# Order of issue on the DMA queue of a fused attention kernel: stack copies ahead of the text values' trip through DRAM

**Profile.** How to read it: one execution, slowest core, us unless ns; L and a number is a source line. 1 busy time by engine, 2 the same in 40 slices (tenths; PEclk the granted TensorE clock), 3 DMA queues, 4 the chain that set the end, 5 groups by cost and what they waited for, 6 DMA issues and landing times.

```text
span 835.4 us, 18057 instructions
## 1 busy us (share of the span) xinstructions
PE 734.0 (88%) x6488; PEld 587.4 (70%) x6488; DVE 602.4 (72%) x2020; ACT 408.7 (49%) x809; POOL 375.5 (45%) x647
## 2 busy tenths in 40 slices
PE   2379999967499999999999999988799999999994
PEld 2368888866356767766667667655588898888894
DVE  7948898997378887888888787777255656566552
ACT  4723454343256666666666666654633333333320
POOL 3457999984065454445555444443512210222200
PEclk9699999987779999999999999999999999999998
DMA  7421222112423332222333322220000000000000
GB/s 244 144 64 52 76 64 66 37 43 74 126 72 93 94 95 72 70 78 75 85 94 95 94 75 72 72 73 3 2 1 26 26 26 26 1 26 26 27 26 25
DMA packets 49426, 53.02 MB, mean 63 GB/s; under 512 B 6049, under 2 KB 46905, under 8 KB 49337
## 3 DMA queue, kind: packets, MB, share of 16 engines
q1 hardware_dynamic: 49337, 51.87, 21.2%
HBM read 17.78 MB, written 5.24 MB: 28 GB/s over the span
## 4 chain that ended last, share of the span: by engine, by line
PE 67%; DVE 13%; POOL 6%; ACT 5%; issue 5%; DMA 1%; SPq 1%; DVEq 0%; ACTq 0%; POOLq 0%
PE psum L109 13%; PE psum L111 12%; PE psum L110 12%; PE psum L705 6%; PE psum L1349 4%; PE psum L1303 3%; PE psum L1234 2%; DVE psum L1141 2%; PE psum L1338 2%; POOL parts L965 2%; DVE ff_g_hi L1590 2%; PE psum L1339 2%; POOL prob L1431 2%; PE psum L1241 2%; PE psum L1353 2%
## 5 line engine op out<-in xcount | busy, mean ns | idle before, releaser
L1049 ACT ACTIVATE prob<-psum 128x448 f32<-128x448 f32 x256 | 118.8, 550 | 21.7 <-PE psum L1339 21.0
L1431 POOL TENSOR_SCALAR_AFFINE_SELECT prob<-prob 128x256 f32<-128x256 f32 x256 | 100.0, 405 | 42.9 <-ACT prob L1049 38.7
L1564 ACT ACTIVATE ff_g<-psum,b_gelu 128x512 f32<-128x512 f32 x72 | 49.5, 688 | 130.5 <-PE psum L111 129.3
L1141 DVE CUSTOM_DVE_ANT_0 psum<-psum,mask_m 128x256 f32<-128x256 f32 x256 | 101.4, 457 | 13.8 <-PE psum L1303 12.8
L1590 DVE TENSOR_SCALAR ff_g_hi<-ff_g 128x512 fp32r<-128x512 f32 x72 | 44.3, 615 | 79.1 <-ACT ff_g L1564 79.1
L109 PE MATMUL psum<-w_dn_hi,ff_g_hi 128*128 128x256 f32 x288 | 81.5, 283 | 8.3 <-DVE ff_g_lo L1592 8.3
L110 PE MATMUL psum<-w_dn_lo,ff_g_hi 128*128 128x256 f32 x288 | 80.4, 279 | 0.0
L111 PE MATMUL psum<-w_dn_hi,ff_g_lo 128*128 128x256 f32 x288 | 80.2, 279 | 0.0
L1141 DVE DVE_READ_ACCUMULATOR2_ANT nmax<- 128x1 f32 x512 | 71.1, 139 | 0.1
L1530 POOL TENSOR_SCALAR ff_ve<-ff_mv 128x4 f32<-128x4 f32 x9 | 2.5, 281 | 151.0 <-DVE ff_mv L1496 150.9
L1141 DVE CUSTOM_DVE_ANT_0 psum<-psum,mask_q 128x128 f32<-128x128 f32 x256 | 68.2, 326 | 1.5
(11 more groups left out here) (227 smaller groups left out, 2181.5 us busy)
## 6 DMA issues: line engine op xcount, KB each, us to landing
q_st<-parts SPq DMA_DIRECT2D x96, 144.0 KB, 2.9
k_st<-parts SPq DMA_DIRECT2D x96, 144.0 KB, 2.6
x_raw<-in_x SPq DMA_DIRECT2D x16, 256.0 KB, 2.7
xt_raw<-in_xt SPq DMA_DIRECT2D x16, 256.0 KB, 2.7
out_h<-ff_out SPq DMA_DIRECT2D x16, 256.0 KB, 2.5
v_rep<-v_txt_dram SPq DMA_DIRECT2D x16, 128.0 KB
fold_up<-in_w_exp SPq DMA_DIRECT2D x1, 1028.0 KB, 10.5
fold_dn<-in_w_con SPq DMA_DIRECT2D x1, 1024.0 KB, 5.9
```

The source lines that it names most:

```text
L1049: act.activation(prob[:, i % HSLOTS], k.psum[:, SCORE_BANKS[i % 3], 0:W_KT1 + S], ACT.Exp).then_inc(s["exp_done"], 1)
L1141: return dve.tensor_tensor_reduce(scores, scores, mask, -1.0, KEEP, ALU.add, ALU.min, out)
L1431: pool.affine_select(out=v, in_=v, compare_op=ALU.is_ge, fill=0.0, base=0, pattern=[[0, 2], [1, P]], channel_multiplier=-1).then_inc(s["se ...
L1564: act.activation(g[:, c % 2], k.psum[:, UB[c % 2]], ACT.Gelu, bias=k.b_gelu[:, c:c + 1]).then_inc(s["g_ready"], 1)
```

**Old kernel.**

- median of 3 runs (lowest to highest): 836.93 us (835.06 to 837.1)
- profiled execution: its own time / its span in the trace: 837.09 us / 835.4 us
- busy share of PE, PEld, DVE, ACT, POOL: 88%, 70%, 72%, 49%, 45%
- chain that ended last, by engine: PE 67%, DVE 13%, POOL 6%, ACT 5%, issue 5%, SPq 1%
- chain, lines of GpSimd in it: L965 2%, L1431 2%
- copies into the stacks: 96 + 96, median 2.9 and 2.6 us to landing
- loads of `v_rep`: 16, of 128 KB
- TensorE idle ahead of L1329 in step 3, until ACT `v_aug` L1065: 7.6 us, once
- queue's issues of `mrow` (L1003) in two successive middle steps: at 345.50 and 369.14 us

**Task.**

```python
h = _L0_tok_ref(x, ...)                       # (16, 256, 256)
h = jnp.concatenate([h, txt], axis=1)         # (16, 288, 256)
h = h + _L0_attn_ref(_layernorm(h), ...)
h = h + _L0_ffn_ref(_layernorm(h), ...)

# inside _L0_attn_ref, per head
scores = einsum('bhqd,bhkd->bhqk', q, k) / sqrt(hd)
scores = where(causal, scores, -10000.0)
ctx = einsum('bhqk,bhkd->bhqd', softmax(scores), v)
```

**Modification.** The block that stores the text values to DRAM (once, for the first batch) and loads them back (for each batch) is moved behind the block that copies the parts into the stacks, within the same step of the queue. No instruction is added or taken away, and the order on the other engines stays.

```diff
             if b := turn.batch(3):
                 sp.wait_ge(s["mT_ready"], b.n + 1)
                 sp.dma_start(q_st[b.stack][SR:SR + NPARTS], mrow[:]).then_inc(mrow_loaded[b.stack], 16)
-            if b := turn.batch(2):
-                if starts(b):
-                    sp.wait_ge(s["v_txt_out"], 1)
-                    sp.dma_start(k.v_txt_dram.rearrange("(t p) d -> p t d", p=P), v_txt).then_inc(s["v_txt_stored"], 16)
-                    sp.wait_ge(s["v_txt_stored"], 16)
-                wait_since(sp, s["v_rep_put"], b.n - 1)
-                wait_since(sp, s["v_rep_in"], b.n * 16)
-                sp.dma_start(v_rep[b.parity][:], k.v_txt_dram[LT * b.n:LT * b.n + LT].unsqueeze(0).broadcast_to([4, LT, D])
-                             ).then_inc(s["v_rep_in"], 16)
             if b := turn.batch(1):
                 u = b.stack
                 ...
                 for x, r in ((0, 0), (0, 1), (1, 0), (0, 2), (1, 1), (1, 2)):
                     sp.wait_ge(s[("part_h", "part_m", "parts_ready")[r]], b.n * 2 + (x + 1))
                     ...
                             sp.dma_start(stack[i:SR:len(slots)].rearrange("d (a t) q -> d a (t q)", t=2),
                                          parts[:, r, x]).then_inc(stack_loaded[u], 16)
+            if b := turn.batch(2):
+                if starts(b):
+                    sp.wait_ge(s["v_txt_out"], 1)
+                    sp.dma_start(k.v_txt_dram.rearrange("(t p) d -> p t d", p=P), v_txt).then_inc(s["v_txt_stored"], 16)
+                    sp.wait_ge(s["v_txt_stored"], 16)
+                wait_since(sp, s["v_rep_put"], b.n - 1)
+                wait_since(sp, s["v_rep_in"], b.n * 16)
+                sp.dma_start(v_rep[b.parity][:], k.v_txt_dram[LT * b.n:LT * b.n + LT].unsqueeze(0).broadcast_to([4, LT, D])
+                             ).then_inc(s["v_rep_in"], 16)
```

**Effect.** Run time went up by 16.4%.

| | before | after |
|---|---|---|
| median (lowest to highest), us | 836.98 (835.06 to 837.1) | 973.83 (972.45 to 974.89) |
| ratio, 95% interval | | 1.164 (1.1617 to 1.1663) |
| span of the profiled execution, us | 835.4 | 972.6 |

The page after: busy time per engine, the granted clock in 40 slices, and the chain by engine.

A forecast was written before the change was run, and what follows sets the result against it. The prediction took attention as a loop of about 23.6 us per step with GpSimd on the chain of waits; 836.9 + 101.5 + 42 - 7.6 = 973 us, given as 970 us, 8 in 10 between 922 and 992.

The forecast's parts named there:

- The delay of a step: GpSimd's put of the text values, steps 3 to 16: begins 7.25 us late, 14 x 7.25 = 101.5 us in all.
- No slack: GpSimd and TensorE in attention: almost no slack, so the put, 7.25 us late, delays the selects and TensorE waits.
- The clock: TensorE after idling some 7.6 us: granted clock 0.50 may add up to 3.8 us a step; 3 taken, thus 42 us.
- The single gain of step 2: Step 2: second batch's copies no longer held behind the trip through DRAM, which should remove a 7.6 us wait once.
- The sum: Whole kernel: 836.9 + 101.5 + 42 - 7.6 = 973 us, given as 970; chance of slower by over 0.3% 0.96.

**Why the prediction was right.**

The main cause of the 137 us: the loads of the text values for the batches after the first are issued 12 us later in each step of the attention pipeline, and GpSimd, which works through its list in order, stops at the put (its copy of these values from `v_rep` into `v_aug`), with the causal selects of another batch (the masking of its exponentials) behind it. On average the put starts 7.6 us later in its step than before. TensorE waits for these selects, 108.8 us in 14 waits, where it waited 3.9 us before; the rest of the loss is matmuls at half clock behind these waits. With the changed queue kept and the put moved behind the selects, the kernel took 823.6 us, 1.4% less than the kernel before, and the waits were 1.2 us: the late load costs next to nothing once nothing urgent stands behind its consumer.

Point by point:

- The delay of a step. Forecast: 7.25 us, from the last copy's end in the queue plus the first batch's 4.14 us from issue to put. Measured in step 8, from the step's first DMA to the put: 16.67 us for 9.25, so 7.42 us. Two small misses offset each other there: the load went out 12.75 us into the step, where 357.86 - 345.50 = 12.36 was forecast, and took 404.30 - 400.38 = 3.92 us from issue to put. Over steps 4 to 16 the means are 12.94 and 3.95 us, and the delay 7.6 us. The first copies into the stacks go out 2.34 us into step 8, where it was 2.33: as forecast, nothing is won in such a step.
- No slack. Forecast: nearly none. It held: in step 8 TensorE's wait for the first selects went from 0.33 to 7.77 us, by 7.44 us for a delay of 7.42. In a window of 4 us TensorE, VectorE, ScalarE and GpSimd all had nothing to do, and the step of 23.64 us became 34.13 us.
- The clock. Forecast: 3 us a step, a choice below the 3.8 us by which the stretch from put to last select was longer in one step of the kernel before, behind an idle stretch of like length. Measured in step 8: the granted clock fell from 1.00 to 0.50 (2.4 to 1.2 GHz) during the wait, and the stretch behind it took 12.91 instead of 9.86 us, 3.05 us more. With 56 matmuls of no use put into each of these waits, the clock stood at 1.00 in a middle step (0.99 on average in mid-attention, for 0.81), the stretch took 9.86 us again, and the kernel 939.32 instead of 973.83 us. So of a step's mean growth of 10.3 us (34.06 for 23.75 us, from the start of step 4 to that of step 17), about 7.5 to 7.8 are the wait and 2.5 to 2.8 the clock: TensorE's waits for the selects grew by 104.9 us over 14 steps, and such a step took 31.54 us with the wait filled. As a mean, the forecast 3 us were a little too many. The Trainium skill, "TensorE: Matmul & The Clock Gate", Part 1 (The HAM clock gate), says that the default state is throttled and that activity releases the throttle; the run with the filled waits agrees, at 1.00 where an unfilled wait shows 0.50.
- The single gain of step 2. Forecast: 7.6 us, as the second batch's copies into the stacks no longer stand behind the store and load of the text values. With the first batch's trip alone moved behind the copies, the kernel took 826.84 against 835.12 us, 8.3 us less: the wait of TensorE ahead of step 3's scores fell from 7.6 to 0.9 us. So the wait gave 6.7 us and not the whole 7.6; the clock, 0.50 there before and 1.00 in this run, had its part in the gain, and the two were not separated.
- The sum. Forecast 970 us (973 by the terms), measured 973.83. That it came so close is in part luck: the wait was forecast 0.2 to 0.5 us a step too small and the clock as much too large, and the clock's 3 us were also counted for step 3, which ran at half clock before as well.

That DMA has only 1% of the chain of waits after is no contradiction: the chain books GpSimd's wait for the load as "issue", 7.36 us in one step, and that share went from 5 to 14%.

**What to carry to other kernels.**

When a DMA is moved back in an in-order queue, look past its consumer to what stands behind the consumer in that engine's list: here an instruction of 0.4 us, for a batch not due until a step later, held up the selects of the batch in work. Either issue such a load early or put its consumer behind everything urgent; and split a move that acts on the first pass and on the steady loop into its two parts, as here the one won 8 us and the other lost about 147 (973.83 us with both, 826.84 with the first pass's alone). The price of a new wait on TensorE was here the wait (at least 7.5 us a step) and the half-clock stretch behind it (some 2.5 us), and a stretch of the old trace that already idled as long showed both.

**What the runs showed of the hardware.**

The load of `v_rep`, 128 KB, took about 4.0 us from issue to put, where a stack copy of 144 KB had landed after a median of 2.6 to 2.9 us. In step 17 of the changed kernel, where it runs with no stack copies beside it and takes 4.05 us, the DMA engines' mean busy share while it moves is about a quarter (time in us, then the columns of the windows above, with the DMA share and GB/s last):

```profile
697.00:697.50 0.50, 0.37 (x4) 0.18 (x3) 0.41 (x1) 0.13 (x1) 0.00 (x0) 1.00 0.24 82
697.50:698.00 0.50, 0.50 (x4) 0.50 (x5) 0.00 (x0) 0.47 (x1) 0.00 (x0) 1.00 0.27 96
```

The Trainium skill, "DMA: Bandwidth & Descriptors", Rules for kernel authors, says that a leading broadcast of c copies, with c under 16, keeps a DMA on at most c engines. This load begins with a broadcast of 4, and the share of 0.24 to 0.27 is about what 4 of 16 engines would give, though a mean share does not show which engines were busy. Whether the load would be faster with another order of its dimensions was not tried.

56 matmuls of no use in each of 14 waits shortened the kernel by 34.5 us (973.83 to 939.32): the granted clock was 0.99 on average from 250 to 550 us, for 0.81 without them, while GpSimd waited for the loads as long as before (129.2 us, and 126.8 without them).
